# Five tiles instead of four take the turned half-float route, four last sums on GpSimd, and new orders on every engine

## Chip, cores and metric

One core of one Trainium2 chip runs the kernel. The metric is device time in microseconds, the median of several runs. The profile is of one execution of its own.

## What is computed

```
def fake_quant(x, scale, zp):
    q = clip(round(x / scale + zp), 0, 255)
    return (q - zp) * scale

def L0_xattn(x1, x2):                      # x1 (2, 512, 1024), x2 (2, 1024, 1024)
    return matmul(fake_quant(x1), fake_quant(x2))

def L0_ffn(x, route_w, A, Bw):             # 8 experts, rank 16
    logits = einsum('bsd,ed->bse', x, route_w)
    v, i = top_k(logits, 1)
    h = einsum('bsd,erd->bser', x, A)
    wh = (one_hot(i) * v)[..., None] * h
    return einsum('bser,eor->bso', wh, Bw)

x = x + L0_xattn(layernorm(x), ctx)
x = x + L0_ffn(layernorm(x))
```

All tensors are float32. x has 1024 rows of 1024 in two batches, ctx is 8 MB.

## The kernel before

The 1024 rows of x are eight tiles t = 0 to 7 of 128 rows, tiles 0 to 3 in the first batch, 4 to 7 in the second. ctx is sixteen blocks (b, k) of 128 x 1024, eight for each batch.

For each tile: row statistics on VectorE (`half_stats`, `var_of`), a square root on ScalarE (`root`), one Newton step (`newton`, on VectorE for tiles 0 to 3, on GpSimd for 4 to 7), quantising on ScalarE (`quantise_half`, or `quantise` and `centre` for tiles 5 to 7), turning of the quantised rows (on TensorE for tiles 0 to 4, by a DMA of SyncE's queue, `transpose_a1`, for 5 to 7, which lands in `a1T`). GpSimd quantises each ctx block into `q2` (`quantise_ctx`). `q2` has eight slots, so a block of the second batch overwrites one of the first, and waits until tile 3 has used it (`block_free`, `main_done`). TensorE multiplies: `block_product(t, k)` is two matmuls of 512 columns, `half_product(t, h, part)` four of them for one half of the columns. `join(t, h)` on VectorE adds the product to x and sums the row.

The second layernorm is folded into the router and the down projection, one weight `wT` of 136 columns. A WHOLE tile (0, 1, 2, 7) is turned in float32 on TensorE (`transpose_x2`), evicted by ScalarE (`copy_x2T`) and multiplied in float32 (`logits`, eight matmuls in each half). A SPLIT tile (3 to 6) is scaled and cut into two half floats: `high_part_of_x2` on ScalarE, `scale_x2` and `low_part_of_x2` on GpSimd. The parts are turned by two DMAs (`transpose_high`, `transpose_low`) and multiplied by weights cut in the same way (`logits_high` 16 matmuls, `logits_low` 8). The low part of the weight is made once on VectorE by `low_part_of_w`, whose large instruction (L726) reads two SBUF tensors. Then `pick` (VectorE) takes the best expert, `transpose_wh` (TensorE), `copy_whT` (ScalarE) and `split_whT` (VectorE) turn and split the chosen row, `lora(t, h)` is three matmuls, and the last sum is `finish` on VectorE, or `take` on ScalarE followed by `add` on GpSimd for tiles 4 to 6. SyncE stores.

Every engine's order is written out by hand at the end of its block, and so is SyncE's, whose queue issues all loads, all turning DMAs and all stores one after another, each behind its own wait.

Of the kernel before, what the change touches and what calls it, by code (L numbers as in the profile page):

```python
# [8 lines left out]
F16 = mybir.dt.float16  # L9
# [6 lines left out]
P = 128  # L16
# [9 lines left out]
def build(nc, x, ctx_in, given_in, w_in, b_in, out):  # L26
# [4 lines left out]
    K = D // P  # L31
# [25 lines left out]
    with ExitStack() as stack:  # L57
# [69 lines left out]

        def x2_split(t):
            return ctx_f[:, SPLIT.index(t), :].bitcast(F16)

        def x2_split_T(t):
            return ctx_f[:, len(SPLIT) + SPLIT.index(t), :].bitcast(F16).rearrange("p (k m) -> p k m", m=P)

# [60 lines left out]
        def _(sp):  # L194
            def load_x(t):
                sp.dma_start(x_all[:, t, :], x_dram[t]).then_inc(x_landed[t], 16)  # L196

            def load_ctx(b, k):
                sp.dma_start(ctx_f[:, b * K + k, :], ctx_dram[b, k]).then_inc(ctx_landed[b * K + k], 16)  # L199
# [39 lines left out]
            load_ctx(0, 4)  # L239
            load_ctx(0, 5)  # L240
            load_x(4)
            load_ctx(0, 6)
            load_ctx(0, 7)
            load_x(5)
            load_w()
            load_b()
            load_ctx(1, 0)
            load_x(6)
            load_x(7)
# [4 lines left out]
            load_ctx(1, 5)  # L254
            load_ctx(1, 6)
            load_ctx(1, 7)
            transpose_a1(5)
            store(0)
            transpose_a1(6)
            transpose_high(3)  # L260
            transpose_low(3)
            transpose_a1(7)
# [20 lines left out]
        def _(pool):  # L283
# [96 lines left out]
            quantise_ctx(0, 3)  # L380
            take_offset(1)
            quantise_ctx(0, 4)
# [19 lines left out]
            scale_x2(3)  # L402
            take_offset(4)
            low_part_of_x2(3)
            take_offset(5)
# [4 lines left out]
            low_part_of_x2(5)  # L410
            take_offset(7)
            scale_x2(6)
            low_part_of_x2(6)
            add(4, 0)
# [7 lines left out]
        def _(act):  # L422
# [119 lines left out]
            row_sum(0)  # L542
            evict_a1T(0)
            quantise_half(1, 0)
# [10 lines left out]
            quantise_half(3, 1)  # L555
            evict_a1T(3)
            root(4)
            row_sum(3)
# [3 lines left out]
            high_part_of_b()  # L562
            copy_x2T(0, 1)
            root(5)
            square(0)
            sums_of_w()
            quantise_half(4, 1)
            copy_x2T(1, 0)
            root(6)
            square(1)  # L570
            copy_x2T(1, 1)
            quantise(5)
            copy_x2T(2, 0)
            copy_whT(0)
            copy_x2T(2, 1)
            centre(5)
            square(2)
            evict_a1T(4)
            square(3)
            high_part_of_w()  # L580
            copy_whT(1)
            root2(3)
            quantise(6)
            root(7)
            centre(6)
            high_part_of_x2(3)
            row_sum(4)
            square(4)
            quantise(7)
            copy_whT(2)  # L590
            root2(4)
            centre(7)
            high_part_of_x2(4)
            square(5)
            root2(5)
            high_part_of_x2(5)
            square(6)
            copy_whT(3)
            root2(6)
            copy_x2T(7, 0)  # L600
            high_part_of_x2(6)
            copy_whT(4)
            square(7)
# [3 lines left out]
            copy_x2T(7, 1)  # L607
# [8 lines left out]
        def _(dve):  # L616
# [162 lines left out]
            evict_a1T(0)  # L779
            factors(1)  # L780
            newton(1)
            half_stats(2, 0)
            half_stats(2, 1)
            var_of(2)
            evict_a1T(1)
            factors(2)
# [7 lines left out]
            split_rest()  # L794
            half_stats(4, 0)
            half_stats(4, 1)
            var_of(4)
            evict_a1T(3)
            half_stats(5, 0)
            join(0, 0)  # L800
            join(0, 1)
            half_stats(5, 1)
            join(1, 0)
            var_of(5)
            join(1, 1)
            mean2(0)
            half_stats(6, 0)
            mean2(1)
            half_stats(6, 1)
            join(2, 0)  # L810
            variance2(0)
            var_of(6)
            join(2, 1)
            pick(0)
            half_stats(7, 0)
            variance2(1)
            mean2(2)
            join(3, 0)
            split_whT(0)
            join(3, 1)  # L820
            evict_a1T(4)
            mean2(3)
            finish(0, 0)
            pick(1)
            scales_of_w()
            finish(0, 1)
            half_stats(7, 1)
            split_variance2(3)
            variance2(2)
            var_of(7)  # L830
            scale2(3)
            split_whT(1)
            low_part_of_w()
            join(4, 0)
            join(4, 1)
            mean2(4)
            pick(2)
            gain2(3)
            split_variance2(4)
            join(5, 0)  # L840
            join(5, 1)
            scale2(4)
            finish(1, 0)
            mean2(5)
            split_whT(2)
            join(6, 0)
            finish(1, 1)
            join(6, 1)
            split_variance2(5)
            gain2(4)  # L850
            mean2(6)
            scale2(5)
            pick(3)
            finish(2, 0)
            join(7, 0)
            split_variance2(6)
            split_whT(3)
            scale2(6)
            gain2(5)
            finish(2, 1)  # L860
            pick(4)
            join(7, 1)
            finish(3, 0)
            split_whT(4)
            mean2(7)
            finish(3, 1)
            pick(5)
            split_whT(5)
            variance2(7)
            gain2(6)  # L870
# [8 lines left out]
        def _(pe):  # L879
            def own_banks(t, h):  # L880

                if t == HEAD:
                    pe.wait_ge(joined, 2 * 2 + h + 1)
                    pe.wait_ge(x2T_ready, 2 * len([u for u in WHOLE if u < 2]) + h + 1)
                else:
                    pe.wait_ge(res_ready[0], h + 1)
# [162 lines left out]
            fill(3)  # L1049
            block_product(0, 0)  # L1050
            transpose_a1(1, 0)
            block_product(0, 1)
            block_product(1, 0)
            transpose_a1(1, 1)
            block_product(0, 2)
            block_product(0, 3)
            block_product(1, 1)
            block_product(1, 2)
            transpose_a1(2, 0)
            block_product(1, 3)  # L1060
            transpose_a1(2, 1)
            block_product(2, 0)
            block_product(0, 4)
            block_product(2, 1)
            block_product(1, 4)
            block_product(2, 2)
            block_product(1, 5)
            block_product(2, 3)
            transpose_a1(3, 0)
            block_product(0, 5)  # L1070
            transpose_a1(3, 1)
            block_product(2, 4)
            block_product(1, 6)
            block_product(0, 6)
            block_product(0, 7)
            block_product(3, 0)
            block_product(1, 7)
            block_product(3, 1)
            block_product(2, 5)
            transpose_x2(0, 0)  # L1080
            block_product(2, 6)
            transpose_x2(0, 1)
            block_product(3, 2)
            block_product(2, 7)
            block_product(3, 3)
            transpose_x2(1, 0)
            block_product(3, 4)
            sum_w()
            logits(0, 0)
            block_product(3, 5)  # L1090
            logits(0, 1)
            transpose_x2(1, 1)
            block_product(3, 6)
            logits(1, 0)
            transpose_x2(2, 0)
            block_product(3, 7)
            transpose_wh(0)
            transpose_x2(2, 1)
            logits(1, 1)
            transpose_a1(4, 0)  # L1100
            lora(0, 0)
            logits(2, 0)
            transpose_a1(4, 1)
            logits(2, 1)
            lora(0, 1)
            block_product(4, 0)
            transpose_wh(1)
            block_product(4, 1)
            block_product(4, 2)
            block_product(5, 0)  # L1110
            block_product(4, 3)
            block_product(5, 1)
            block_product(4, 4)
            block_product(5, 2)
            block_product(4, 5)
            block_product(4, 6)
            block_product(5, 3)
            block_product(4, 7)
            block_product(5, 4)
            lora(1, 0)  # L1120
            block_product(5, 5)
            block_product(5, 6)
            block_product(5, 7)
            lora(1, 1)
            half_product(6, 0, 0)
            transpose_wh(2)
            half_product(6, 0, 1)
            half_product(6, 1, 0)
            logits_high(3)
            half_product(6, 1, 1)  # L1130
            lora(2, 0)
            logits_low(3)
            lora(2, 1)
            half_product(7, 0, 0)
            half_product(7, 0, 1)
            transpose_wh(3)
            half_product(7, 1, 0)
            transpose_x2(7, 0)
            logits_high(4)
            lora(3, 0)  # L1140
            logits_low(4)
            half_product(7, 1, 1)
            lora(3, 1)
            transpose_wh(4)
            logits_high(5)
            transpose_x2(7, 1)
# [43 lines left out]
```

## Time and profile before

| what | us |
|---|---|
| median of 3 runs (lowest, highest) | 80.04 (79.84, 80.19) |
| the profiled execution | 80.09 |
| its span | 78.2 |
| outside of the span | 1.89 |
| TensorE busy | 70.6 (90%) |
| VectorE, ScalarE, GpSimd busy | 58.9, 57.9, 58.6 |

Shares of busy time are means over the span. The order within the kernel has to be read from each engine's timeline. A busy matmul is longer than the spacing between two in a row, because they overlap, so costs on TensorE are taken from the chain of work, which shows the spacing. The granted clock of TensorE is full speed over the whole span.

### The profile page before, as it was taken

Reading aid. Unit: us, or ns where it says so; the run is one execution under the profiler, and the core shown is the slowest. Engines: PE = TensorE matmul, PEld = TensorE weight load, DVE = VectorE, ACT = ScalarE, POOL = GpSimd, SP = SyncE. Lnnn points to the kernel's source line nnn. Section 1 sums busy time; section 2 is a strip of 40 time slices with the busy share of each in tenths; the row PEclk is TensorE's granted clock in tenths of the full one; section 3 lists DMA queues with packets and bytes.
Section 4 is the critical chain, followed back from the end, with each engine's and each line's share of the span. In section 5 each row is a group of like instructions: output and inputs, shape, how many; then the busy total and the mean of one; then the engine's idle time right before and its main releaser. Section 6 shows DMA issues by size and latency. Waiting matters only on the chain.

```text
span 78.2 us, 1525 instructions
## 1 busy us (share of the span) xinstructions
PE 70.6 (90%) x447; PEld 44.1 (56%) x447; DVE 58.9 (75%) x221; ACT 57.9 (74%) x100; POOL 58.6 (75%) x83
## 2 busy tenths in 40 slices
PE   4999986999989999989999999999999999997700
PEld 1333532454536698877944456575486897793500
DVE  4378799989739959999999699989793995435340
ACT  4993999999369995899999979994954179434300
POOL 6972858583988799999897899688997606993900
PEclk9999999999999999999999999999999999999999
DMA  0699999999999999997616093969897689966265
GB/s 0 192 329 417 415 423 413 411 411 409 413 415 402 409 409 411 411 406 293 144 23 268 4 199 65 74 113 208 164 125 134 134 189 398 354 264 266 104 248 197
DMA packets 17096, 20.85 MB, mean 267 GB/s; under 512 B 12352, under 2 KB 12352, under 8 KB 17088
## 3 DMA queue, kind: packets, MB, share of 16 engines
q1 hardware_dynamic: 16944, 20.75, 80.9%
q8 instruction: 4, 0.07, 0.4%
q14 instruction: 4, 0.03, 0.1%
q10 hardware_dynamic: 144, 0.00, 0.1%
HBM read 13.67 MB, written 4.19 MB: 228 GB/s over the span
## 4 chain that ended last, share of the span: by engine, by line
PE 46%; DMA 21%; SPq 14%; DVE 13%; issue 2%; ACT 0%; DVEq 0%
DMA x_all<-in_x_dram 21%; PE bank L909 18%; SPq L199 8%; PE bank L1003 5%; PE bank L991 5%; PE bank L1031 5%; PE bank L1033 4%; PE bank L1032 4%; SPq L196 3%; PE bank L1010 3%; DVE x_all L682 3%; DVE stats L637 2%; DVE x_all L760 2%; PE bank L1016 1%; PE bank L970 1%
## 5 line engine op out<-in xcount | busy, mean ns | idle before, releaser
L909 PE MATMUL bank<-q,a1T 128*128 128x512 f16 x128 | 31.5, 379 | 0.5 <-issue 0.2
L304 POOL TENSOR_SCALAR q<-ctx_f,fixed,given 128x1024 uint8<-128x1024 f32 x16 | 19.1, 1197 | 4.9 <-DMA ctx_f<-in_ctx_dram 4.6
L909 PEld LDWEIGHTS bank<-q,a1T 128*128 128x128 f16 x128 | 11.6, 98 | 12.9 <-issue 1.7
L682 DVE SCALAR_TENSOR_TENSOR x_all<-bank,fixed,x_all 128x512 f32<-128x512 f32 x16 | 11.6, 742 | 1.5 <-PE bank L909 1.5
L637 DVE BATCH_NORM_STATS2 stats<-x_all 128x6 f32<-128x512 f32 x16 | 10.6, 685 | 2.8 <-DMA x_all<-in_x_dram 2.7
L344 POOL TENSOR_TENSOR x_all<-ctx_f,x_all 128x512 f32<-128x512 f32 x6 | 7.6, 1273 | 4.9 <-ACT ctx_f L518 4.7
L1038 PE MATMUL bank<-warm 128*128 128x512 f16 x29 | 9.7, 502 | 1.2 <-DVE warm L763 1.2
L479 ACT ACTIVATE unread<-x_all,ln 128x1024 bf16<-128x1024 f32 x8 | 9.1, 1143 | 1.5 <-DVE ln L691 1.4
L340 POOL TENSOR_TENSOR ctx_f<-bT,ctx_f 128x1024 f16<-128x1024 f32 x4 | 8.6, 2140 | 0.9 <-ACT ctx_f L510 0.7
L439 ACT ACTIVATE q<-x_all,shift,scale 128x512 uint8<-128x512 f32 x10 | 7.7, 810 | 1.9 <-DVE shift L661 1.1
L991 PE MATMUL bank<-wT,x2T 128*128 128x136 f32 x64 | 8.7, 280 | 0.0
L1031 PE MATMUL bank<-b_hi,whT_hi 128*128 128x512 f32 x16 | 7.9, 491 | 0.8 <-DVE whT_lo L755 0.7
L991 PEld LDWEIGHTS bank<-wT,x2T 128*128 128x128 f32 x64 | 8.3, 190 | 0.5
L760 DVE SCALAR_TENSOR_TENSOR x_all<-bank,offset,x_all 128x512 f32<-128x512 f32 x10 | 7.4, 745 | 1.1 <-PE bank L1033 1.1
L1038 PEld LDWEIGHTS bank<-warm 128*128 128x128 f16 x29 | 3.4, 123 | 6.1 <-issue 3.9
L1033 PE MATMUL bank<-b_hi,whT_lo 128*128 128x512 f32 x16 | 6.3, 396 | 0.0
L1032 PE MATMUL bank<-b_lo,whT_hi 128*128 128x512 f32 x16 | 6.2, 390 | 0.0
L518 ACT ACTIVATE ctx_f<-bank,offset 128x512 f32<-128x512 f32 x6 | 4.1, 689 | 2.7 <-PE bank L1033 2.7
L451 ACT ACTIVATE unread<-q,fixed 128x1024 f16<-128x1024 f16 x5 | 5.7, 1134 | 0.0
L336 POOL TENSOR_SCALAR bT<-x_all,ln 128x1024 f32<-128x1024 f32 x4 | 4.8, 1198 | 1.0 <-DVE ln L706 1.0
L510 ACT ACTIVATE ctx_f<-x_all,ln 128x1024 f16<-128x1024 f32 x4 | 4.9, 1235 | 0.5 <-DVE ln L706 0.5
L471 ACT COPY x2T<-bank 128x512 f32<-128x512 f32 x8 | 4.6, 579 | 0.4 <-PE bank L970 0.4
(115 smaller groups left out, 127.6 us busy)
## 6 DMA issues: line engine op xcount, KB each, us to landing
ctx_f<-in_ctx_dram SPq DMA_DIRECT2D x16, 512.0 KB, 14.5
x_all<-in_x_dram SPq DMA_DIRECT2D x7, 512.0 KB, 11.7
out_dram<-x_all SPq DMA_DIRECT2D x6, 512.0 KB, 3.3
out_dram<-x_all SPq DMA_DIRECT2D x4, 256.0 KB, 2.2
wT<-in_down_dram SPq DMA_DIRECT2D x1, 544.0 KB, 15.4
x_all<-in_x_dram SPq DMA_DIRECT2D x2, 256.0 KB, 3.8
bT<-in_up_dram SPq DMA_DIRECT2D x1, 512.0 KB, 16.9
ctx_f<-ctx_f SPq DMA_TRANSPOSE x8, 3.3
```

The lines of the kernel that those rows point to most:

```text
L304: ts(low_bytes(q2[:, k, :]), ctx_f[:, n, :], r_s2, g_z2, ALU.mult, ALU.add).then_inc(q2_ready, 1)
L340: tt(x2_split(t)[:, D:2 * D], bT[:, :], x2_split(t)[:, 0:D], ALU.subtract).then_inc(low_ready[t], 1)
L479: nc.scalar.activation(unread2[:, :], x_all[:, t, :], ACT.Square, bias=ln2[:, NMEAN2, t:t + 1], accum_out=ln2[:, SQSUM, t:t + 1]).then_inc ...
L637: mark(nc.vector.bn_stats(stats[:, 6 * h:6 * h + 6], x_half(t, h)))
L682: stt(out=x_half(t, h), in0=banks[MAIN[t][h]][:, :], scalar=s12, in1=x_half(t, h), op0=ALU.mult, op1=ALU.add, accum_out=col(SUM0 + h, t)). ...
L760: stt(out=x_half(t, h), in0=banks[LORA[t][h]][:, :], scalar=offset[:, t:t + 1], in1=x_half(t, h), op0=ALU.add, op1=ALU.add).then_inc(res_r ...
L909: return nc.tensor.matmul(banks[MAIN[t][h]][:, :], a1T[:, t, k, :], q2[:, k, H * h:H * h + H], start=(k == 0), stop=(k == K - 1))
L991: last = nc.tensor.matmul(banks[LOGIT[t]][:, 0:W], x2T[:, i % 2, k, :], wT[:, k, :], start=(k == 0), stop=(k == K - 1))
L1031: nc.tensor.matmul(o, whT_hi[:, t % 2, :], b_hi[:, n], start=True, stop=False)
L1032: nc.tensor.matmul(o, whT_hi[:, t % 2, :], b_lo[:, n], start=False, stop=False)
L1033: nc.tensor.matmul(o, whT_lo[:, t % 2, :], b_hi[:, n], start=False, stop=True).then_inc(lora_done, 1)
L1038: nc.tensor.matmul(banks[5][:, :], warm[:, 0:P], warm[:, :], start=True, stop=True)
```

## The change

- `SPLIT` is (2, 3, 4, 5, 6): tile 2 goes from the float32 route to the two half floats. `LOW_ON_POOL` is the same five. Its buffers lie in other ctx blocks (`SPLIT_AT`, `SPLIT_T_AT`), and the wait of `high_part_of_x2` on `q2_ready` follows them.
- `ADD_ON_POOL` is (3, 4, 5, 6): tile 3's last sum goes from `finish` on VectorE to `take` on ScalarE and `add` on GpSimd.
- The orders of all engines and of SyncE's queue are new. Among them: b and w are loaded ahead of x5, x4 ahead of ctx block 5, x7 after block (1, 5); `newton(5)` and `newton(6)` on GpSimd stand one block later; the first tile's transposes and the logits of tiles 0 and 1 stand earlier against the products of tile 3; all products of tiles 6 and 7 stand ahead of `logits_high(3)`; `lora(1, ..)` and `lora(2, ..)` stand later.

```diff
-    SPLIT = (3, 4, 5, 6)
+    SPLIT = (2, 3, 4, 5, 6)
-    LOW_ON_POOL = (3, 4, 5, 6)
-    ADD_ON_POOL = (4, 5, 6)
+    LOW_ON_POOL = SPLIT
+    ADD_ON_POOL = (3, 4, 5, 6)
...
+        SPLIT_AT = (0, 1, 2, 3, K)
+        SPLIT_T_AT = (4, 5, 6, 7, K + 1)
...
-                if t == SPLIT[0]:
-                    act.wait_ge(q2_ready, K)
+                act.wait_ge(q2_ready, max(K, SPLIT_T_AT[SPLIT.index(t)] + 1))
```

GpSimd's order, second batch:

```diff
             quantise_ctx(1, 0)
+            quantise_ctx(1, 1)
             newton(5)
-            quantise_ctx(1, 1)
-            take_offset(3)
             quantise_ctx(1, 2)
             quantise_ctx(1, 3)
+            take_offset(3)
             quantise_ctx(1, 4)
+            quantise_ctx(1, 5)
             newton(6)
-            quantise_ctx(1, 5)
             quantise_ctx(1, 6)
             quantise_ctx(1, 7)
             newton(7)
+            scale_x2(2)
+            low_part_of_x2(2)
+            take_offset(4)
+            take_offset(5)
             scale_x2(3)
...
+            add(3, 0)
+            add(3, 1)
             add(4, 0)
```

TensorE's new order from the logits of tile 1 on:

```
            block_product(4, 5)
            logits(1, 1)
            block_product(5, 0)
            block_product(4, 6)
            block_product(5, 1)
            block_product(5, 2)
            block_product(5, 3)
            block_product(5, 4)
            block_product(5, 5)
            block_product(4, 7)
            block_product(5, 6)
            block_product(5, 7)
            logits_high(2)
            half_product(6, 0, 0)
            half_product(6, 0, 1)
            half_product(6, 1, 0)
            transpose_wh(1)
            half_product(6, 1, 1)
            half_product(7, 0, 0)
            half_product(7, 0, 1)
            lora(1, 0)
            logits_low(2)
            half_product(7, 1, 0)
            half_product(7, 1, 1)
            lora(1, 1)
            transpose_x2(7, 0)
            transpose_wh(2)
            logits_high(3)
            logits_low(3)
            logits_high(4)
            lora(2, 0)
            lora(2, 1)
```

VectorE's new order around `low_part_of_w`, which stood after `split_whT(1)` before:

```
            finish(0, 1)
            half_stats(7, 0)
            half_stats(7, 1)
            var_of(7)
            join(3, 1)
            mean2(3)
            low_part_of_w()
```

## Rows read from the trace of the kernel before

**Rows 1.** Page: span, and busy time of each engine.

```profile
span 78.2 us, 1525 instructions
...
PE 70.6 (90%) x447; PEld 44.1 (56%) x447; DVE 58.9 (75%) x221; ACT 57.9 (74%) x100; POOL 58.6 (75%) x83
```

**Rows 2.** Windows: stretch, length, busy (count) of each engine, granted clock, DMA share, GB/s.

```profile
22.00:30.00 8.00, 7.75 (x49) 5.24 (x49) 6.37 (x20) 7.15 (x17) 7.00 (x12) 1.00 1.02 409
...
40.00:46.00 6.00, 6.00 (x29) 2.85 (x28) 5.11 (x18) 5.95 (x10) 5.31 (x8) 1.00 0.41 125
```

**Rows 3.** Timeline, the end: start, us, engine, line, work [idle before, releaser].

```profile
69.01 1.09 PE L991 MATMUL bank<-wT,x2T 128*128 128x136 f32 x8
...
70.14 0.36 DVE L737 SCALAR_TENSOR_TENSOR bank<-w_sum,ln,bank 128x136 f32<-128x136 f32 x1 [0.34 <-PE bank L991]
...
72.99 2.67 SPq L229 DMA_DIRECT2D out_dram<-x_all  x4
```

**Rows 4.** Chain that ended last, in order of time: start, us, what.

```profile
36.69 0.93 PE bank L991 x8
...
38.83 0.23 PE bank L1031
...
40.08 5.18 PE bank L909 x24
...
50.68 0.95 PE bank L1003 x16
...
59.50 0.49 PE bank L1010 x8
...
62.61 0.44 PE bank L970 x4
```

**Rows 5.** Timeline of GpSimd.

```profile
24.02 1.34 POOL L325 TENSOR_TENSOR w_fold<-wT 128x544 f32<-128x544 f32 x1 [0.16 <-DMA wT<-in_down_dram]
...
27.16 2.36 POOL L348 TENSOR_TENSOR b_lo<-bT,b_hi 128x1024 fp32r<-128x1024 f32 x1 [0.41 <-ACT b_hi L527]
29.51 1.20 POOL L304 TENSOR_SCALAR q<-ctx_f,fixed,given 128x1024 uint8<-128x1024 f32 x1
...
37.16 0.19 POOL L310 TENSOR_SCALAR ln<-mean_var 128x1 f32<-128x1 f32 x1
...
38.63 3.55 POOL L304 TENSOR_SCALAR q<-ctx_f,fixed,given 128x1024 uint8<-128x1024 f32 x3
...
42.77 1.38 POOL L311 TENSOR_SCALAR ln<-ln 128x1 f32<-128x1 f32 x1
...
45.12 1.20 POOL L336 TENSOR_SCALAR bT<-x_all,ln 128x1024 f32<-128x1024 f32 x1
...
59.72 2.14 POOL L340 TENSOR_TENSOR ctx_f<-bT,ctx_f 128x1024 f16<-128x1024 f32 x1 [0.58 <-ACT ctx_f L510]
65.14 5.14 POOL L344 TENSOR_TENSOR x_all<-ctx_f,x_all 128x512 f32<-128x512 f32 x4 [3.29 <-ACT ctx_f L518]
```

**Rows 6.** Line 311: its four instructions, ns min/median/max.

```profile
L311 POOL TENSOR_SCALAR ln<-ln x4: 340/340/1382, 22.2 to 42.8; 128x1 f32<-128x1 f32 x4
```

**Rows 7.** Timeline of VectorE: the large instruction of `low_part_of_w`.

```profile
42.66 1.28 DVE L726 SCALAR_TENSOR_TENSOR w_split<-wT,w_scale,w_split 128x1024 f16<-128x1024 f32 x1
```

**Rows 8.** Page, groups of instructions: busy us, mean ns of one, idle before.

```profile
L682 DVE SCALAR_TENSOR_TENSOR x_all<-bank,fixed,x_all 128x512 f32<-128x512 f32 x16 | 11.6, 742 | 1.5 <-PE bank L909 1.5
L637 DVE BATCH_NORM_STATS2 stats<-x_all 128x6 f32<-128x512 f32 x16 | 10.6, 685 | 2.8 <-DMA x_all<-in_x_dram 2.7
```

**Rows 9.** Timeline of ScalarE: tile 7 quantised and centred.

```profile
47.52 1.23 ACT L456 ACTIVATE q_u<-x_all,shift,scale 128x1024 uint8<-128x1024 f32 x1
...
49.26 1.14 ACT L463 ACTIVATE a<-q_u,fixed 128x1024 f16<-128x1024 uint8 x1
50.29 0.19 ACT L463 ACTIVATION_READ_ACCUMULATOR a<-q_u,fixed 128x1 f32 x1
```

**Rows 10.** Timeline of TensorE: `block_product(4, 0)`, and tile 7's first products.

```profile
39.36 0.60 PE L909 MATMUL bank<-q,a1T 128*128 128x512 f16 x2
...
54.39 1.90 PE L909 MATMUL bank<-q,a1T 128*128 128x512 f16 x8
```

**Rows 11.** Tile `a1T`: its DMAs, from issue to landing.

```profile
DMA to landing us min/median/max: 3.1/3.2/3.8
```

More of the change, by code:

```diff
@@ L254, in _ @@
             load_ctx(1, 5)
+            load_x(7)
             load_ctx(1, 6)
@@ L555, in _ @@
             quantise_half(3, 1)
+            row_sum(3)
+            root(4)
             evict_a1T(3)
-            root(4)
-            row_sum(3)
+            high_part_of_b()
             quantise_half(4, 0)
@@ L561, in _ @@
             copy_x2T(0, 0)
-            high_part_of_b()
-            copy_x2T(0, 1)
-            root(5)
+            quantise_half(4, 1)
             square(0)
             sums_of_w()
-            quantise_half(4, 1)
+            copy_x2T(0, 1)
+            square(1)
+            root(5)
             copy_x2T(1, 0)
-            root(6)
[L570 to L579, printed above, removed]
+            evict_a1T(4)
+            square(2)
+            quantise(5)
+            root2(2)
+            copy_whT(0)
+            centre(5)
+            copy_x2T(1, 1)
+            root(6)
+            high_part_of_x2(2)
             high_part_of_w()
-            copy_whT(1)
-            root2(3)
             quantise(6)
@@ L585, in _ @@
             centre(6)
+            square(3)
+            quantise(7)
+            root2(3)
+            centre(7)
+            row_sum(4)
             high_part_of_x2(3)
-            row_sum(4)
             square(4)
-            quantise(7)
-            copy_whT(2)
[L591 to L597, printed above, removed]
+            copy_whT(1)
+            root2(4)
+            square(5)
+            high_part_of_x2(4)
+            root2(5)
+            square(6)
+            high_part_of_x2(5)
+            copy_whT(2)
+            root2(6)
+            high_part_of_x2(6)
+            copy_x2T(7, 0)
             copy_whT(3)
-            root2(6)
-            copy_x2T(7, 0)
-            high_part_of_x2(6)
+            square(7)
+            take(3, 0)
+            copy_x2T(7, 1)
             copy_whT(4)
-            square(7)
+            take(3, 1)
             take(4, 0)
@@ L797, in _ @@
             var_of(4)
+            split_rest()
             evict_a1T(3)
-            half_stats(5, 0)
             join(0, 0)
             join(0, 1)
+            mean2(0)
+            join(1, 0)
+            join(1, 1)
+            half_stats(5, 0)
+            mean2(1)
+            join(2, 0)
             half_stats(5, 1)
-            join(1, 0)
+            join(2, 1)
             var_of(5)
-            join(1, 1)
-            mean2(0)
+            variance2(0)
+            mean2(2)
+            scales_of_w()
@@ L807, in _ @@
             half_stats(6, 0)
-            mean2(1)
+            evict_a1T(4)
+            pick(0)
+            split_variance2(2)
             half_stats(6, 1)
-            join(2, 0)
-            variance2(0)
             var_of(6)
-            join(2, 1)
-            pick(0)
+            scale2(2)
+            split_whT(0)
+            join(3, 0)
+            variance2(1)
+            finish(0, 0)
+            finish(0, 1)
             half_stats(7, 0)
-            variance2(1)
-            mean2(2)
@@ L818, in _ @@
-            join(3, 0)
-            split_whT(0)
+            half_stats(7, 1)
+            var_of(7)
             join(3, 1)
-            evict_a1T(4)
             mean2(3)
[L823 to L827, printed above, removed]
+            low_part_of_w()
             split_variance2(3)
-            variance2(2)
-            var_of(7)
+            join(4, 0)
             scale2(3)
-            split_whT(1)
-            low_part_of_w()
@@ L834, in _ @@
-            join(4, 0)
             join(4, 1)
             mean2(4)
-            pick(2)
-            gain2(3)
-            split_variance2(4)
+            pick(1)
             join(5, 0)
             join(5, 1)
+            gain2(3)
+            mean2(5)
+            split_variance2(4)
+            gain2(2)
+            split_whT(1)
             scale2(4)
-            finish(1, 0)
-            mean2(5)
-            split_whT(2)
             join(6, 0)
-            finish(1, 1)
+            split_variance2(5)
@@ L848, in _ @@
             join(6, 1)
-            split_variance2(5)
-            gain2(4)
+            join(7, 0)
             mean2(6)
             scale2(5)
+            gain2(4)
+            pick(2)
+            join(7, 1)
+            finish(1, 0)
+            split_variance2(6)
+            split_whT(2)
+            finish(1, 1)
+            scale2(6)
             pick(3)
             finish(2, 0)
-            join(7, 0)
-            split_variance2(6)
+            mean2(7)
             split_whT(3)
-            scale2(6)
+            pick(4)
@@ L859, in _ @@
+            finish(2, 1)
+            gain2(6)
+            variance2(7)
             gain2(5)
[L860 to L863, printed above, removed]
             split_whT(4)
-            mean2(7)
-            finish(3, 1)
             pick(5)
             split_whT(5)
-            variance2(7)
-            gain2(6)
             pick(6)
@@ L1101, in _ @@
[L1101 to L1109, printed above, removed]
+            block_product(3, 2)
+            block_product(3, 3)
+            transpose_a1(4, 0)
+            transpose_x2(1, 0)
+            transpose_a1(4, 1)
+            block_product(3, 4)
+            logits(0, 1)
+            block_product(3, 5)
@@ L1110, in _ @@
+            block_product(3, 6)
+            block_product(4, 0)
+            logits(1, 0)
+            transpose_wh(0)
+            block_product(3, 7)
+            block_product(4, 1)
+            transpose_x2(1, 1)
+            block_product(4, 2)
+            lora(0, 0)
+            lora(0, 1)
+            block_product(4, 3)
+            block_product(4, 4)
+            block_product(4, 5)
+            logits(1, 1)
             block_product(5, 0)
-            block_product(4, 3)
+            block_product(4, 6)
@@ L1125, in _ @@
             half_product(6, 0, 0)
-            transpose_wh(2)
             half_product(6, 0, 1)
             half_product(6, 1, 0)
-            logits_high(3)
+            transpose_wh(1)
             half_product(6, 1, 1)
-            lora(2, 0)
-            logits_low(3)
-            lora(2, 1)
             half_product(7, 0, 0)
             half_product(7, 0, 1)
+            lora(1, 0)
+            logits_low(2)
+            half_product(7, 1, 0)
+            half_product(7, 1, 1)
+            lora(1, 1)
@@ L1136, in _ @@
+            transpose_x2(7, 0)
+            transpose_wh(2)
+            logits_high(3)
+            logits_low(3)
+            logits_high(4)
+            lora(2, 0)
+            lora(2, 1)
             transpose_wh(3)
-            half_product(7, 1, 0)
-            transpose_x2(7, 0)
-            logits_high(4)
+            logits_low(4)
+            transpose_x2(7, 1)
             lora(3, 0)
-            logits_low(4)
-            half_product(7, 1, 1)
+            logits_high(5)
+            transpose_wh(4)
```

86 lines of the change are left out of this document (32 added, 54 removed).

## The prediction

> **What bounds the kernel now.** I read the page first: TensorE is busy 90% of a span of 78.2 us, no other engine above 75% [rows 1]. Shares hide stages, so the windows come next: TensorE misses only 0.25 us of the 8 between 22 and 30, and nothing from 40 to 46, at full clock [rows 2]; the other late stretches look the same. Loads still run then, and GpSimd turns each landed ctx block into `q2`. The end is a chain: `logits(7, 1)` is the last large work of TensorE, `pick(7)` starts on VectorE at 70.14, and transpose, split, `lora(7)`, `finish` and stores follow, 8.06 us to the end of the span [rows 1, 3]. This tail is the same code in both kernels. So the question is when `logits(7, 1)` ends, and that is TensorE's remaining work plus every wait on the way.
>
> **What tile 2's move saves on TensorE.** Out go two transposing halves of 0.44 and two logit halves of 0.93, in come 0.95 for `logits_high` and 0.49 for `logits_low` [rows 4]: 2.74 against 1.44, a saving of 1.30 us if TensorE never waits for anything new. Taken alone that gives 78.8. One block product costs 5.18 / 12 = 0.432 us for two matmuls [rows 4].
>
> **What covers it: GpSimd's quantising.** In the kernel before, `quantise_ctx(1, 0)` starts at 29.51, after `fold_w` (from 24.02, when w lands) and `low_part_of_b`, which waited 0.41 for ScalarE's `high_part_of_b` [rows 5]. The new order loads b first and makes `high_part_of_b` earlier, so this wait goes: 29.1. w stays at the same place by bytes, so 24.02 stays. From the first quantising on, the list up to `quantise_ctx(1, 7)` has the same members: eight blocks, `newton(5)`, `newton(6)` and one `take_offset`; in before it ran from 29.51 to 42.18 without a pause [rows 5], 12.67 us. The last block is then ready at 41.8, and with 1.18 for one block of the three that took 3.55, block (1, 6) at 40.6 to 40.7. `newton` costs 38.63 - 37.16 = 1.47.
>
> When does TensorE want block (1, 6)? Before, it began `block_product(4, 0)` at 39.36 [rows 10] with everything of the first batch and tile 2's float32 work done. The new order reaches `block_product(4, 6)` with 2.74 less done and seven products more, 7 x 0.432 = 3.02: 39.64. The reordered head costs up to 0.3 more (VectorE's first `evict_a1T` now stands behind a `half_stats` of 0.69 [rows 8]); I take 39.9. So TensorE stands still for 0.7 to 1.0 us at (4, 6), because the work that used to cover GpSimd's quantising is what was taken away. Between there and tile 7's first products stand nine block products (3.89), `logits_high(2)` (0.95), four half products of tile 6 (3.46) and a small transpose (0.11): TensorE arrives at `half_product(7, 0, 0)` at 40.7 + 8.4 = 49.1.
>
> **What stands before tile 7.** `half_product(7, 0, 0)` needs `a1T` of tile 7, and the chain to it is serial: `newton(7)` on GpSimd, `quantise(7)` 1.23, `root2(3)` 0.1 and `centre(7)` with its sum on ScalarE (49.26 to 50.48), and the turning DMA, 3.1 to 3.8 us from issue to landing [rows 9, 11]. `newton(7)` begins at 41.8 and needs 1.47, so 43.3 in itself.
>
> Here a row speaks against the change. One of four executions of L311 took 1.38 us, the others 0.34, and it is the one at 42.77, while VectorE's L726 (42.66 to 43.94) read two SBUF tensors; it ended just after it [rows 5, 6, 7]. That is 1.04 us more on `newton(7)`. Where does L726 fall in the new order? It follows `finish(0, 1)`, which needs `lora(0, 1)`. That product waits for `copy_x2T(1, 1)` behind `centre(5)`, itself behind `newton(5)`; by the same durations it ends near 37.0. VectorE then has one last sum of 0.7, two `half_stats` of 0.64 each, a variance of 0.6, `join(3, 1)` with its copy 0.85 [rows 8] and some small ones: L726 comes up at about 40.8. GpSimd is then in its unbroken run of quantising until 41.8, so either VectorE waits and takes the inputs at 41.8 ahead of `newton(7)`, or it goes first and pushes `quantise_ctx(1, 7)`. Both put about 1.0 to 1.3 us on the end of `newton(7)`: 44.35 with the 1.04 of the row.
>
> The Trainium skill (SBUF — State Buffer, Who interferes with whom) says that a VectorE instruction with two SBUF inputs contends with a GpSimd instruction that reads SBUF, and that whoever issues first makes the other block fully. The row at 42.77 agrees with it. By this rule alone, with the full 1.28 us of L726 lost, the sum below would be 0.24 us higher.
>
> From 44.35: 1.2 and 0.1 and 1.24 give `centre(7)` at 46.9, and the median landing of 3.2 [rows 11] gives 50.1. TensorE arrives at 49.1 and waits a second time, 1.0 us.
>
> **The sum.** In before, from the start of tile 7's products to `pick(7)` it was 70.14 - 54.39 = 15.75 us [rows 3, 10], TensorE nearly without a gap. The new order has more left at that point: `logits_low(2)` 0.49, tile 3's logits 1.44, four halves of `lora(1)` and `lora(2)` at three times 0.23 and some 0.06 for a change of weights (3.0), a small transpose (0.1), together 5.0 [rows 4]. 50.1 + 20.75 = 70.85, which is 0.71 later than 70.14. Against the profiled execution, 80.09, that is 80.8; its own time lies 0.05 above the median of the runs, which I leave.
>
> **The other parts.** GpSimd gets `scale_x2(2)` and `low_part_of_x2(2)`, 1.3 + 2.14 us [rows 5]. Before, its chain of four tiles started at 45.12 and ended with the one at 59.72, at 61.86. Now it starts about 0.7 earlier, has 3.4 more, and loses some 1.8 of pauses: 62.7 to 63.2. Its turning DMA lands 3.2 later, by 66.4, and `logits_low(6)` comes up near 67.2, so this is hidden by about 0.8 us; the low parts of tiles 4 and 5 have 0.4 to 1.3. If the cover is gone, each 0.1 us of lateness is 0.1 us of time. SyncE's queue has two DMAs more, of 1.2 us each, behind `transpose_a1(7)` where it matters; `store(1)` to `store(5)` stand behind all of them as before. The stores get out later only if the last turning DMA does. `add(3, ..)` costs GpSimd 2 x 1.28 [rows 5] ahead of `add(4, 0)`; six sums after 63.0 end at 70.7, and `take(6, 0)` is not before 71.5: hidden. VectorE loses two `finish` of 0.74 and ScalarE gains two `take` in a stretch where it has pauses: nothing. `lora(4, ..)` now waits for ScalarE's `take(3, ..)`, with `copy_whT` and `take(4, 0)` queued behind it; `take(3, 1)` ends by 64.2 and `lora(4, 1)` starts at about 64.7: nothing, up to 0.3. `lora(3, 1)` waits for `finish(2, 1)`, which now stands behind `pick(4)`: 0 to 0.4. Other orders of the head (x4 earlier, ctx block 5 later by one load, `row_sum` moved) change which work runs beside the loads: between -0.3 and +0.4 at 24 us, and nothing at (4, 6), since GpSimd and not TensorE decides there.
>
> **Rivals.**
> 1. L726 does not reach `newton(7)` (it comes up before GpSimd's `quantise_ctx(1, 6)`, or GpSimd's operations pass it). `a1T` of tile 7 lands at 49.1 to 49.3, as TensorE arrives: 49.1 + 20.75 = 69.85, 0.3 less, 79.8. For it: one event is thin evidence. Against it: GpSimd is busy without a pause in that stretch.
> 2. Faster: GpSimd does not gate. If block (1, 6) is ready when TensorE arrives at 39.9 and tile 7 lands by 48.3, the 1.30 of saved work comes through, less the 0.3 of the head: 79.1. It decides from GpSimd 0.8 us ahead of my walk, which needs w or the first quantising that much earlier. Against it: w's place in bytes is unchanged.
> 3. The same, but with the 3.8 us landing of [rows 11] and the longer block: 50.9, so 81.5. Or the low parts of tiles 4 to 6 land late by 0.6 us beside the second wait, which ends at the same time.
> 4. The change does not do what it says: tile 2 stays in float32. The diff excludes it; under 1%.
>
> **How the numbers follow.** Main case 0.45, at 80.8 (80.5 to 81.1). Rival 1 0.25, at 79.8 (79.5 to 80.2). Rival 2 0.14, at 79.1. Rival 3 0.15, at 81.5. The range of 79.3 to 81.5 leaves out most of rival 2 and the upper half of rival 3. A measurement of this kernel can tell about 0.5% (0.4 us) from no change. Faster by more than that, under 79.6: rival 2 and a third of rival 1, 0.23. Within it: the rest of rival 1 and the lower edge of the main case, 0.29. Slower: 0.48.
>
> **What would show it.** In the profile after: TensorE idle before `block_product(4, 6)`, released by GpSimd L304, near 40.7; `low_part_of_w`'s large instruction between 40.5 and 42.5, and one GpSimd instruction beside or after it longer by about 1 us; TensorE idle before tile 7's first product, released by the DMA into `a1T`, near 50. Wrong if TensorE has no idle time of 0.5 us between 36 and 52, if `low_part_of_w` runs with no GpSimd instruction stretched, or if a wait for a low part stands ahead of `logits_low`.

## The result, and the profile after

The changed kernel takes 80.87 us (median of 6 runs, 80.55 to 82.24) against 80.12 in the same session: a ratio of 1.0091, 95% interval 1.0066 to 1.0117. That is 0.7 us slower, where 80.8 and "slower" were forecast. Some executions of a kernel are over 1.5% longer than its fastest; the ratios and intervals leave them out, and so do the times given from here on (the changed kernel's median is then 80.84 us).

The page of the changed kernel, as [rows 1]:

```profile
span 78.8 us, 1537 instructions
...
PE 68.2 (87%) x447; PEld 42.2 (54%) x447; DVE 59.0 (75%) x221; ACT 59.2 (75%) x102; POOL 64.3 (82%) x87
```

By busy time TensorE has 2.4 us less to do and GpSimd 5.7 more, and the span is 0.6 longer. The windows, as [rows 2]: stretch, length, busy (count) of each engine, clock, DMA share, GB/s.

```profile
22.00:30.00 8.00, 7.64 (x51) 5.07 (x52) 7.10 (x29) 7.29 (x17) 7.19 (x11) 1.00 1.02 408
40.00:46.00 6.00, 4.78 (x28) 2.45 (x29) 4.22 (x11) 4.81 (x9) 5.64 (x9) 1.00 0.66 177
```

TensorE was busy for all of the 6 us from 40 to 46; now it misses 1.2. Its timeline there, and at the products of tile 7 and the end:

```profile
38.50 1.09 PE L1003 MATMUL bank<-wT,x2T 128*128 128x136 f32 x8
41.22 4.48 PE L921 MATMUL bank<-q,a1T 128*128 128x512 f16 x20 [1.63 <-POOL q L310]
45.53 1.11 PE L1015 MATMUL bank<-w_split,ctx_f 128*128 128x136 f16 x16
46.48 2.75 PE L921 MATMUL bank<-q,a1T 128*128 128x512 f16 x12
49.07 0.27 PE L1028 MATMUL bank<-ident,wh 128*128 128x128 f32 x1
49.18 2.87 PE L921 MATMUL bank<-q,a1T 128*128 128x512 f16 x12
...
67.30 0.65 PE L1022 MATMUL bank<-w_split,ctx_f 128*128 128x136 f16 x8
...
69.56 1.09 PE L1003 MATMUL bank<-wT,x2T 128*128 128x136 f32 x8
```

The twenty matmuls from 41.22 are ten block products, so the first is `block_product(5, 0)`, and the pause of 1.63 us lies ahead of it. The profile names GpSimd's L310 as releaser, but (5, 0) needs only block (1, 0), which was ready ten microseconds before. What it does need is tile 5's turned rows. Their DMA, on the tile `a1T` and of the stretch up to 36.5 us (the line's durations are of the issue in ns, then its start):

```profile
L217 SPq DMA_TRANSPOSE a1T<-a x1: 1312/1312/1312, 35.7 to 35.7; - x1
DMA to landing us min/median/max: 5.5/5.5/5.5
```

35.7 + 5.5 is 41.2: they land as TensorE starts. In the kernel before none of the three DMAs into `a1T` took over 3.8 us [rows 11]. The pause before tile 7 is inside the last group of 12 matmuls (2.87 long where the same group without a pause is 2.75), so 0.12 us.

GpSimd and VectorE around `low_part_of_w`:

```profile
39.46 2.38 POOL L310 TENSOR_SCALAR q<-ctx_f,fixed,given 128x1024 uint8<-128x1024 f32 x2
41.81 0.19 POOL L316 TENSOR_SCALAR ln<-mean_var 128x1 f32<-128x1 f32 x1
41.97 1.35 POOL L317 TENSOR_SCALAR ln<-ln 128x1 f32<-128x1 f32 x1
...
43.98 0.34 POOL L320 TENSOR_SCALAR shift<-scale,ln,given 128x1 f32<-128x1 f32 x1
```

```profile
40.81 1.10 DVE L735 SCALAR_TENSOR_TENSOR w_split<-wT,w_scale,w_split 128x64 f16<-128x64 f32 x1
41.83 1.27 DVE L737 SCALAR_TENSOR_TENSOR w_split<-wT,w_scale,w_split 128x1024 f16<-128x1024 f32 x1
...
70.69 0.36 DVE L748 SCALAR_TENSOR_TENSOR bank<-w_sum,ln,bank 128x136 f32<-128x136 f32 x1 [0.34 <-PE bank L1003]
```

This is the stretched instruction of [rows 5, 6] again, and now it shows on both sides. VectorE's small L735 comes up at 40.81 and lasts 1.10 us, to 41.91, just behind the end of GpSimd's quantising at 41.84; then the large L737 holds the inputs until 43.10, and GpSimd's L317 takes 1.35 instead of 0.34. `pick(7)` starts at 70.69, 0.55 later than in [rows 3]: this is what reaches the end.

### The profile page after: what moved, and what is told of

Same layout as the page of the kernel before. It is cut to its first block, busy times and chain, and to the rows that moved or that the text cites. A ratio compares the mean times of both kernels' runs of the same rounds, so it can differ in the third digit from the quotient of the medians.

```text
span 78.8 us, 1537 instructions
## 1 busy us (share of the span) xinstructions
PE 68.2 (87%) x447; PEld 42.2 (54%) x447; DVE 59.0 (75%) x221; ACT 59.2 (75%) x102; POOL 64.3 (82%) x87
## 4 chain that ended last, share of the span: by engine, by line
PE 39%; DMA 20%; POOL 18%; SPq 9%; issue 5%; DVE 4%; ACT 0%; POOLq 0%; DVEq 0%
DMA wT<-in_down_dram 20%; PE bank L921 15%; POOL q L310 10%; PE bank L1015 6%; SPq L203 5%; PE bank L1043 4%; PE bank L1045 3%; PE bank L1044 3%; PE bank L1022 3%; POOL b_lo L354 3%; PE bank L1003 2%; SPq L200 2%; DVE x_all L771 2%; POOL w_fold L331 2%; PE bank L1028 1%
## 5 line engine op out<-in xcount | busy, mean ns | idle before, releaser
L310 POOL TENSOR_SCALAR q<-ctx_f,fixed,given 128x1024 uint8<-128x1024 f32 x16 | 19.1, 1203 | 4.7 <-DMA ctx_f<-in_ctx_dram 4.5
L350 POOL TENSOR_TENSOR x_all<-ctx_f,x_all 128x512 f32<-128x512 f32 x8 | 10.0, 1273 | 1.3 <-ACT ctx_f L527 1.2
L346 POOL TENSOR_TENSOR ctx_f<-bT,ctx_f 128x1024 f16<-128x1024 f32 x5 | 10.7, 2140 | 0.2
L1050 PE MATMUL bank<-warm 128*128 128x512 f16 x29 | 8.2, 437 | 1.2 <-DVE warm L774 1.2
L527 ACT ACTIVATE ctx_f<-bank,offset 128x512 f32<-128x512 f32 x8 | 5.5, 690 | 4.3 <-PE bank L1045 4.3
L771 DVE SCALAR_TENSOR_TENSOR x_all<-bank,offset,x_all 128x512 f32<-128x512 f32 x8 | 5.9, 748 | 1.7 <-PE bank L1045 1.6
L519 ACT ACTIVATE ctx_f<-x_all,ln 128x1024 f16<-128x1024 f32 x5 | 6.2, 1231 | 1.0 <-DVE ln L717 1.0
L1003 PEld LDWEIGHTS bank<-wT,x2T 128*128 128x128 f32 x48 | 6.3, 190 | 0.5
L1003 PE MATMUL bank<-wT,x2T 128*128 128x136 f32 x48 | 6.5, 279 | 0.0
L342 POOL TENSOR_SCALAR bT<-x_all,ln 128x1024 f32<-128x1024 f32 x5 | 6.0, 1199 | 0.5 <-POOL ctx_f L346 0.5
L466 ACT ACTIVATE q_u<-x_all,shift,scale 128x1024 uint8<-128x1024 f32 x3 | 3.7, 1240 | 2.9 <-POOL shift L320 2.9
```

What stands on the lines that cost most here:

```text
L310: ts(low_bytes(q2[:, k, :]), ctx_f[:, n, :], r_s2, g_z2, ALU.mult, ALU.add).then_inc(q2_ready, 1)
L346: tt(x2_split(t)[:, D:2 * D], bT[:, :], x2_split(t)[:, 0:D], ALU.subtract).then_inc(low_ready[t], 1)
L350: tt(x_half(t, h), last_half(t, h), x_half(t, h), ALU.add).then_inc(res_ready[t], 1)
L1003: last = nc.tensor.matmul(banks[LOGIT[t]][:, 0:W], x2T[:, i % 2, k, :], wT[:, k, :], start=(k == 0), stop=(k == K - 1))
L1050: nc.tensor.matmul(banks[5][:, :], warm[:, 0:P], warm[:, :], start=True, stop=True)
```

## The experiments

**The changed kernel again, the shared read, and tile 5's DMA.** Four kernels on one chip.

The first has no edit.

> The changed kernel as it is, once more. Its first profile has TensorE idle from 39.6 to 41.2 us, ahead of block_product(5, 0), and tile 5's turned rows landing 5.5 us after their issue, at 41.2. If that late landing belongs to the kernel, both come back within 0.3 us; if it was chance, the landing takes the 3.1 to 3.8 us of the other turning DMAs and TensorE goes on by 40.7.

Measured: 80.81 us, ratio 1.0089 (1.0057 to 1.0121). The pause is 1.67 us and the landing 5.5. It belongs to the kernel. The trace is of an execution that took 81.77 us, and it shows a wait near the end that the first trace does not have:

```profile
68.52 0.65 PE L1022 MATMUL bank<-w_split,ctx_f 128*128 128x136 f16 x8 [0.95 <-DMA ctx_f<-ctx_f]
```

This is `logits_low(6)`. Its turning DMA, issued at 63.7, took 4.8 us from issue to landing, where the first trace has 3.0 for the same DMA. So this wait comes and goes between executions of one and the same kernel.

The second takes most of the read of two SBUF tensors away, and sets the rest of the low weight to zero at the start, so this part of the computation is left out:

```diff
-                stt(out=w_split[:, 1, :, E:W], in0=wT[:, :, E:W], ... in1=w_split[:, 0, :, E:W],
+                stt(out=w_split[:, 1, :, E:E + 8], in0=wT[:, :, E:E + 8], ... in1=w_split[:, 0, :, E:E + 8],
```

> Changed kernel in which the large instruction of low_part_of_w computes 8 of the 128 columns of each block (the rest of the low weight is set to zero at the start, so this part of the computation is left out). GpSimd's newton(7) should lose its stretched instruction and end near 43.3 us instead of 44.3, and tile 7's turned rows land near 49.1. Theory A, two gates that open at the same time: TensorE reaches tile 7's first product at 50.0 anyway because it started late at (5, 0), so the time changes by less than 0.15 us. Theory B, the shared read is what the change pays: 0.6 to 1.0 us faster.

Measured: 80.51 us, ratio 1.0056 (1.0033 to 1.008). GpSimd's timeline:

```profile
39.12 2.37 POOL L310 TENSOR_SCALAR q<-ctx_f,fixed,given 128x1024 uint8<-128x1024 f32 x2
41.46 0.19 POOL L316 TENSOR_SCALAR ln<-mean_var 128x1 f32<-128x1 f32 x1
41.62 0.34 POOL L317 TENSOR_SCALAR ln<-ln 128x1 f32<-128x1 f32 x1
```

So L317 is back to 0.34 and the read was its cause. Tile 7's rows are issued at 45.5 instead of 46.9 and land at 48.7 (of these 1.4 us, 0.3 were there before the read: GpSimd's quantising stands 0.34 earlier in this trace), yet TensorE starts (5, 0) at 41.16 and tile 7's products at 50.0. The median is 0.3 us lower, between the two theories' numbers, with intervals that overlap; the profile shows 0.12 of it at tile 7. The shared read is a small part of what is paid, not the 1.0 us of my sum.

The third issues tile 5's DMA behind the last load:

```diff
+            sp.wait_ge(ctx_landed[B * K - 1], 16)
             transpose_a1(5)
             transpose_high(2)
```

> Changed kernel in which SyncE issues tile 5's turning DMA only after the last ctx block has landed, some 1.5 us later. If the loads in flight are what stretches it to 5.5 us, it lands at 40.4 to 40.8, before or with the 41.2 of now, and TensorE goes on at 40.4 to 40.7. If loads have no part in it, it lands near 43 and the kernel is 1 us or more slower. Theory A: the time changes by less than 0.15 us, as tile 7's turned rows still land near 50.1. A rival in which the late start at (5, 0) is the whole loss: 0.5 us faster.

Measured: 81.14 and 81.18 us, two executions, without an interval. Issued at 38.5 it lands after 3.3 us, not 5.5, but that is 41.8, 0.6 later than now, and TensorE starts at 41.96. So a DMA issued after the loads isn't stretched; the wait for the loads costs more than it gives. The landing was expected at 40.4 to 40.8, because the last block landed a microsecond later than assumed.

> Both edits together (again with most of the low weight left out). Theory A: TensorE starts (5, 0) at 40.5 and tile 7 at 49.1 to 49.4, so the kernel is 0.5 to 0.9 us faster than the changed one, though neither edit alone gives more than 0.15. Theory B: the same gain as without the shared read alone.

Measured: 81.22 and 81.27 us, again only two, with TensorE's start at 42.05. As the hold itself lost time, this pair couldn't open both gates; it only shows that without the shared read nothing is gained when (5, 0) starts late.

**Is it tile 2's new DMA behind tile 5's?**

```diff
             transpose_a1(5)
+            sp.wait_ge(ctx_landed[B * K - 1], 16)
             transpose_high(2)
```

> Changed kernel in which tile 2's high part is issued to its turning DMA only after the last ctx block has landed (near 38.5 us instead of 37.4), so that tile 5's turning DMA has the queue to itself behind the loads. Theory C, the new transfer of tile 2 right behind it is what stretches tile 5's DMA from 3.1 to 5.5 us: tile 5 lands by 39.5, TensorE goes on to wait for GpSimd's block (1, 6) at 40.7, and the kernel is 0 to 0.4 us faster, no more, as tile 7's turned rows still land at 50.1. Theory D, the loads in flight stretch it: nothing changes, (5, 0) starts at 41.2.

> The same, and also without the large shared read (8 of 128 columns of each block of the low weight are computed, the rest is left out as zero). Theory C: both gates of tiles 5 and 7 open early, only GpSimd's block (1, 6) is left, 0.5 to 0.9 us faster than the changed kernel. Theory D: the same as without the shared read alone, about 0.3 faster.

Measured: 80.66 us, ratio 1.0095 (1.0062 to 1.0129), and 80.50, ratio 1.005 (1.0009 to 1.0092). Tile 5's DMA still takes 5.6 and 5.7 us (the first trace is of an execution of 81.84 us, the second of one of 80.45), with tile 2's issued at 39.1 and 38.7, long after, and `store(0)` at 40.7 and 40.2. Theory C falls, and `store(0)` is excluded as well. Over all the runs, nine traces have tile 5's issue between 35.3 and 36.0: eight of them show 5.5 to 5.8 us, all landing between 41.0 and 41.5; issues at 36.8 and 38.5 have 3.1 and 3.3.

**GpSimd relieved, and a kernel meant to beat both.** `low_part_of_b` moves from GpSimd to VectorE, behind `mean2(1)`, where it waits for `fold_w`:

```diff
-            low_part_of_b()
...
             mean2(1)
+            low_part_of_b()
```

> Changed kernel in which low_part_of_b runs on VectorE (about 1.3 us from 26.7, two inputs in SBUF) instead of GpSimd (2.37 us). GpSimd should start its second batch 1.0 us earlier, with everything up to newton(7). If GpSimd's quantising is what TensorE waits for, the kernel is 0.6 to 1.0 us faster. If tile 5's landing behind the loads is, it stays at 41.2 and the gain is under 0.3 us.

Measured: 81.21 us, ratio 1.0173 (1.0122 to 1.0225), slower. GpSimd did not start 1.0 us earlier, as expected, but 0.3: its first quantising waited 2.12 us for TensorE's `block_product(3, 2)` and began at 28.81, where it had begun at 29.11. But in this kernel tile 5's rows landed after 3.9 us, and TensorE's timeline shows what lies behind that gate:

```profile
39.62 0.59 PE L926 MATMUL bank<-q,a1T 128*128 128x512 f16 x2
40.41 4.06 PE L926 MATMUL bank<-q,a1T 128*128 128x512 f16 x18 [0.20 <-POOL q L310]
...
49.83 1.90 PE L926 MATMUL bank<-q,a1T 128*128 128x512 f16 x8 [0.33 <-DMA a1T<-a]
...
68.02 0.65 PE L1027 MATMUL bank<-w_split,ctx_f 128*128 128x136 f16 x8 [0.67 <-DMA ctx_f<-ctx_f]
```

With (5, 0) done early, TensorE waits for block (1, 6) at 40.4, and then for tile 7's rows, which land at 49.8. These are the two waits that the prediction had described, at 0.20 and 0.33 us much smaller than it had them. So the changed kernel has three gates, of which the late landing hides nearly all of the other two. A fourth stands at the end: `logits_low(6)` waits 0.67 us, because its DMA, issued at 63.31, took 4.7 us. It is the wait that one of the two traces of the changed kernel has too, so it can't be put down to this edit. What makes the median higher than the changed kernel's, this one trace doesn't show.

> All together, with the output complete: low_part_of_b on VectorE, low_part_of_w after join(4, 0) (behind newton(7), so that it stretches a scaling of tile 2 instead), logits_high(2) two half products later, tile 2's high part held until the loads have landed. By theory C the waits of TensorE between 39 and 41 shrink to 0.5 us and that at tile 7 is gone: 79.6 to 80.0, the time of the kernel before or just under. By theory D tile 5 still lands near 41: 80.3 to 80.6.

Measured: 82.51 us, ratio 1.033 (1.0294 to 1.0367), the slowest of all. Its edits, beside `low_part_of_b` on VectorE and tile 2's DMA held behind the loads:

```diff
             mean2(3)
-            low_part_of_w()
             split_variance2(3)
             join(4, 0)
+            low_part_of_w()
...
-            logits_high(2)
             half_product(6, 0, 0)
             half_product(6, 0, 1)
+            logits_high(2)
```

Tile 5 lands after 3.9 us here too and TensorE is at (5, 0) by 40.13, but tile 7's products are reached only near 51.8. GpSimd's and VectorE's timelines show where the shared read went:

```profile
44.70 2.13 POOL L347 TENSOR_TENSOR ctx_f<-bT,ctx_f 128x1024 f16<-128x1024 f32 x1
```

```profile
44.73 3.18 DVE L737 SCALAR_TENSOR_TENSOR w_split<-wT,w_scale,w_split 128x1024 f16<-128x1024 f32 x1
```

Behind `newton(7)` it meets `low_part_of_x2(2)`, which started 0.03 us earlier, and takes 3.18 us instead of 1.28, 1.9 more on VectorE. `logits_high(2)` needs the low weight that L737 writes until 47.91; it starts at 48.01 behind a pause of 0.82, then `pick(1)` is late and `transpose_wh(1)` waits 0.59. Another 0.39 us is lost at 45.29, where TensorE now waits for tile 6's rows. Moving the read only changed who waits. No complete version tried beats the kernel before.

**Was the saving there in the old order?** The kernel before, with six of the eight steps of tile 2's logits left out:

```diff
-                for k in range(4 * h, 4 * h + 4):
+                for k in (range(4 * h, 4 * h + 4) if t != 2 else (7 * h,)):
```

> The kernel before, with three of the four steps left out in each half of the logits of tile 2, six float32 products, 1.4 us of TensorE's work near 36 us, about what the half floats save (the logits of tile 2 are incomplete). It asks whether that saving was there to be had in the old order. If TensorE's work is the bound, the time falls by 1.2 to 1.4 us. If the landing of tile 7's turned rows (54.35 us, where TensorE waited for it by 0.3 already) stands right behind, TensorE waits there instead and the gain is under 0.4.

Measured: 79.86 us against 80.02, ratio 0.9976 (0.9935 to 1.0017): no gain clear of the noise, and by the interval at most 0.5 us of the 1.4. TensorE pauses where the work was, and again at tile 7:

```profile
38.67 0.59 PE L909 MATMUL bank<-q,a1T 128*128 128x512 f16 x2 [0.50 <-ACT a1T L444]
...
54.29 1.90 PE L909 MATMUL bank<-q,a1T 128*128 128x512 f16 x8 [0.23 <-DMA a1T<-a]
```

TensorE at 90% was not the bound here. `block_product(4, 0)` starts 0.69 us earlier than in [rows 10], as the eviction of tile 4's turned rows on ScalarE (L444) now holds it. And ScalarE's and SyncE's chain to tile 7's rows, which lands at 54.2 to 54.35, stood right behind: tile 7 starts 0.1 us earlier for 1.4 us less work.

**Tile 2 back in float32, in the new orders.** Its turning fills the pause ahead of (5, 0):

```diff
-    SPLIT = (2, 3, 4, 5, 6)
+    SPLIT = (3, 4, 5, 6)
...
             logits(1, 1)
+            transpose_x2(2, 0)
+            transpose_x2(2, 1)
+            block_product(4, 6)
+            logits(2, 0)
+            logits(2, 1)
             block_product(5, 0)
-            block_product(4, 6)
```

> The changed kernel with tile 2 back on the float32 route: its turning and logits fill TensorE's pause ahead of block_product(5, 0), and GpSimd loses 3.3 us, SyncE's queue two turning DMAs. TensorE has 1.4 us more work, of which 1.6 us of pause hides most. Theory A, the move of tile 2 buys nothing because TensorE pauses for what is saved: the same time as the changed kernel or up to 0.5 us faster. Rival, the half floats do pay and only the orders cost: 0.8 to 1.3 us slower than the changed kernel.

Measured: 81.82 us, ratio 1.0218 (1.0189 to 1.0247), 1.0 slower than the changed kernel. The rival is right: within the new orders the half floats do pay. The pause is filled but for 0.2 us, and the second half of tile 7's products starts at 53.15, where it started at 53.06. The rest is lost behind it, first at `transpose_wh(2)`:

```profile
53.15 1.90 PE L915 MATMUL bank<-q,a1T 128*128 128x512 f16 x8
...
56.59 0.33 PE L1024 MATMUL bank<-ident,wh 128*128 128x128 f32 x1 [0.39 <-DVE wh L757]
```

`pick(2)` of a WHOLE tile has one instruction more (0.39 us) and starts 0.9 later in VectorE's order, at 54.99 against 54.09. The later picks follow: that of tile 3 begins at 59.08, not 57.84. The delay is shown; that this place in the order is the best for `pick(2)` is not, so the 1.0 us is that of this order.

**Tile 3's last sum back on VectorE.** The two `finish` stand around `split_whT(4)`.

```diff
-    ADD_ON_POOL = (3, 4, 5, 6)
+    ADD_ON_POOL = (4, 5, 6)
...
+            finish(3, 0)
             split_whT(4)
+            finish(3, 1)
```

> The changed kernel with tile 3's last sum back on VectorE (finish around split_whT(4)), as before. The prediction held this part to cost nothing: within 0.2 us of the changed kernel. If GpSimd's two more sums delay the last stores, it is 0.3 us or more faster; if VectorE was too full for them, slower.

Measured: 81.42 us, ratio 1.0163 (1.0137 to 1.0189), 0.6 slower than the changed kernel. VectorE's timeline shows `finish(3, 1)` at 63.95 and `pick(5)` behind it at 64.61; in the changed kernel `pick(5)` starts at 64.12. `lora(4, 0)` starts at 64.09 instead of 63.89, waiting for `finish(3, 0)`. It is `pick(5)` that carries on: `transpose_wh(5)` behind it starts 0.47 us later, and so does `pick(7)`, at 71.16.

**The product that is ready, first.** With the shared read away as above, and:

```diff
+            block_product(4, 6)
             block_product(5, 0)
-            block_product(4, 6)
```

> The changed kernel with block_product(4, 6) ahead of block_product(5, 0) on TensorE, and without the large shared read (8 of 128 columns of each block of the low weight are computed, the rest left out as zero). TensorE then starts on GpSimd's block (1, 6) at 40.7 instead of on tile 5 at 41.2. Theory A, both gates: 0.3 to 0.4 us faster than with the shared read alone taken away, 80.1 to 80.2. If tile 5's landing decides still, no difference.

Measured: 80.24 us, ratio 1.0028 (1.0007 to 1.0048), 0.27 less than without the shared read alone (0.2 by the ratios, whose intervals overlap; 0.34 in the traces, where `pick(7)` starts at 70.15 and not at 70.49).

```profile
40.39 0.61 PE L922 MATMUL bank<-q,a1T 128*128 128x512 f16 x2 [1.11 <-POOL q L310]
41.22 4.05 PE L922 MATMUL bank<-q,a1T 128*128 128x512 f16 x18 [0.22 <-issue]
```

(4, 6) runs at 40.39, when GpSimd has block (1, 6), and (5, 0) still waits until 41.22 for its DMA. This separates the two gates: one ends at 40.4, the other at 41.2. Together the two edits bring the ratio from 1.0089 to 1.0028, with intervals that don't overlap: about 0.5 of the 0.7 us that the changed kernel lost.

## Why the prediction came out, and which of its steps missed

**Right: the pause is where the float32 work was.** The forecast of "TensorE stands still" between `logits(1, 1)` and (4, 6) holds, and so does GpSimd's timetable: quantising from 29.11 (29.1 forecast), block (1, 6) at 40.65 (40.6 to 40.7), the last at 41.84 (41.8).

**Wrong: the first gate and its size.** I had "TensorE stands still for 0.7 to 1.0 us at (4, 6)", with GpSimd as the cause. It stood still for 1.63 us at (5, 0), one product earlier, for tile 5's turned rows. I hadn't priced that DMA: at 3.2 us it would have landed at 38.9. It took 5.5, and the last of the runs separates the two gates by 0.8 us.

**Right in the mechanism, wrong in its share: the shared read.** L737 came up with L735 at 40.8 as forecast, took the inputs ahead of `newton(7)`, which ended at 44.32 (44.35 forecast), and tile 7's rows, issued at 46.9, landed near 50.1 (50.1). But "TensorE arrives at 49.1 and waits a second time, 1.0 us" was wrong: it arrived at 50.0 and waited 0.12. The two gates stand one behind the other and open for tile 7 at nearly the same moment. The sum starts from the landing at 50.1, which rows 5 to 7 gave rightly, so the total came out. But tile 5's late landing, which the prediction doesn't have, brings TensorE to tile 7 at 50.0 by itself: the same total stood there for another reason, and that is luck. The run without the shared read shows it: 80.51 us and not the 79.8 of rival 1, a gain of 0.3 where the sum had 1.0. The 1.8 us of waits that I had came to 1.63 + 0.12, right in sum and wrong in both parts.

The Trainium skill (SBUF — State Buffer, Who interferes with whom) says that issue order decides who blocks. The runs agree in both directions: L735 took 1.10 us behind GpSimd's quantising, L737 took 3.18 behind an operation of 2.13 that had started 0.03 earlier, and L317 took 1.35 when L737 had started first.

**Wrong by its assumption: the saving "taken alone gives 78.8".** The kernel before doesn't give it: with 1.4 us less work on TensorE it takes 79.86 against 80.02, within the noise. In the new orders tile 2's half floats are worth 1.0 us against the float32 route as it was put back. That run, with the new orders and tile 2 in float32, is 1.7 us slower than the kernel before (ratio 1.0218), so it is the orders that lose. No run has the half floats for tile 2 in the old orders, so what they would give there is not shown.

**Wrong: tile 3's sum "nothing".** It is worth 0.6 us at the place where the two `finish` were put back, since they stand ahead of `pick(5)` and hold the bank of `lora(4, 0)`. Another place on VectorE wasn't tried.

**Low part of tile 6.** GpSimd ends it at 63.59 (62.7 to 63.2 forecast), it lands at 66.6 (66.4), and `logits_low(6)` starts at 67.30 (67.2): hidden by 0.7 (0.8 forecast). Where the landing takes 4.7 or 4.8 us that cover is too small: three traces, the changed kernel's repeat among them, show waits of 0.67 to 0.95 us. The prediction took 3.2 us for it and had a longer landing only in rival 3 (where its 50.9 adds up to 81.6, not 81.5).

**Left open.** What stretches tile 5's DMA. Most of the loads' bytes were over by 37 us in both kernels, yet it lands at 41.0 to 41.5 whether issued at 35.4 or at 35.9. Tile 2's DMA and `store(0)` behind it are excluded: held back, they change nothing, and with tile 2 in float32, where that DMA doesn't exist, it is 5.6 us. Nor is tile 5's DMA the only one: tile 2's, issued at 37.4 in the changed kernel, takes 4.5 us. An issue at 38.5, with the last load landed, gives 3.3 us. But two kernels with issues at 35.64 and 36.12 had 3.9. What sets them apart from the others is `low_part_of_b` on VectorE, and nothing in the queue. The loads in flight fit most of this and don't explain these two.

## What to carry to other kernels

When work is taken off the busiest engine, look at what its place was covering: here a quantised block at 40.7 and a turned tile at 41.2, and further back a chain over ScalarE and SyncE that ends just as the engine arrives. A test for that is one run: leave the same amount of work out of the kernel as it is, and see whether the time moves. And before two waits are added up, check whether the later one would be there if the earlier one were longer.

## What the runs showed of the hardware

- A turning DMA of 256 KB took 3.0 to 3.5 us from issue to landing in most places, 3.7 to 4.9 in some, and 5.5 to 5.8 in eight of the nine traces that issue one between 35.3 and 36.0 us, while the last loads were on their way. The same DMA of one kernel took 3.0 us in one execution and 4.8 in another.
- A VectorE instruction with two inputs in SBUF that computes 64 columns took 1.05 to 1.15 us beside GpSimd's quantising (0.58 when it came up later in it) and 0.28 in the kernel before, and the large one 3.18 us beside GpSimd's subtraction against 1.28. A GpSimd instruction on one column took 1.24 to 1.38 us beside the large one, 0.19 or 0.34 else.
